# Spreading rstd ahead of the gates: two short-format products in place of one fp32 product, in an eight-core audio tower

## The chip, the cores and the metric

The kernel runs on all 8 NeuronCores of one Trainium2 chip. Each core takes four of the 32 sequences and computes their whole output, with no traffic between cores. The metric is the device time of the slowest core in microseconds (us), so a lower number is better.

## The reference, cut to what matters

The network is a depthwise filter, an attention-like block with a long convolution, and a mixture of experts, with a layer norm ahead of each of the last two:

```python
h = tok(x)
h = h + attn(layernorm(h))
h = h + ffn(layernorm(h))          # this layernorm is the one in question

def layernorm(x, eps=1e-05):
    m = mean(x); v = var(x)
    return (x - m) / sqrt(v + eps)

# ffn: gates = softmax(x @ Wg + bg) over 8 experts, the best 2 of them
#      hidden = relu(x @ W1[e] + b1[e]);  eout = hidden @ W2[e] + b2[e]
#      out = sum of eout, weighted with the normalised gates
```

The second layernorm feeds the gates and the experts.

## The kernel before, in words

A core's four sequences are two tiles `t` of two sequences. A tile is 496 tokens (`TOK`), which lie along the free axis; the 128 features lie on the partitions. The program is written engine by engine: each engine runs its list in the written order and waits on semaphores. No scheduler moves anything.

For tile `t` the layer norm ahead of the gates is a chain that passes between the engines. TensorE (PE) subtracts the mean (`prep_xc`); ScalarE (ACT) squares the result and keeps a copy (`prep_sq`); TensorE sums the squares into four columns of 124 tokens (`prep_var`); ScalarE takes a logarithm and an exponential as a first rstd (ACT's `prep_rstd`), and VectorE (DVE) refines it with four small instructions on 124x4 numbers (its own `prep_rstd`). To multiply by rstd, each token's value must stand on all 128 partitions. For this VectorE writes a diagonal matrix with rstd on it (`spread_diag`, L1146, 124x496 numbers), and TensorE multiplies a matrix of ones with it (`prep_rb`, L659) into the PSUM bank `AT`. The VectorE then multiplies (`prep_xn`, L1310), ScalarE writes the high part of the result (`prep_hi`, L985), and the VectorE the low part (`prep_lo`, L1314).

Most products of this kernel are in a short format of 4-byte numbers, fp32r: an operand is split into a high and a low part, and high by high, high by low and low by high are added (three products each, as L628 to L630 and L761 to L765). The product in `prep_rb` is a plain fp32 product instead.

The chain runs in two places.

- **First place (tile 0)**, in the stretch in which the long convolution of the last sequences ends. TensorE has `inverse(b, k, c)` there, 6 short products each (L628 to L630). `inverse(3, 0, ...)` waits for `y_lo`, the low part of the cosine half of the last sequence's product with the kernel's spectrum, and `inverse(3, 1, ...)` for that of the sine half. GpSimd (POOL) computes both (`low_y`, L399), each out of a sum of the VectorE (L1264) and its high part by ScalarE (`y_high`, L967).
- **Second place (tile 1)**, in the middle of the expert loop. That loop has 32 steps `k` per tile. Step `k` is `up(t, k)` (L761 to L765), then on ScalarE the relu `hid` (L1034) and its high part `hid_hi` (L1040), on the VectorE the low part `hid_lo` (L1445), and three steps later `down` (L783, L784, L810), whose last product takes `hid_lo`. After each expert the VectorE scales the result (L1403), GpSimd adds it (L437), and for the first four experts also splits the second half of the weights (L383, L385).

The order around the change on TensorE is, in the first place and then in the second:

```python
            prep_rb(0)
            inverse(2, 1, MC - 1)
            for c in range(MC):
                inverse(3, 0, c)
...
                        if k == 26:
                            prep_rb(1)
```

On the VectorE the order is `product_sum(3, 0)`, `prep_rstd(0)`, `prep_xn(0)`, `product_sum(3, 1)`, `prep_lo(0)` in the first place; in the second, `prep_rstd(1)` stands ahead of `hid_lo` of step 22 and `prep_xn(1)` ahead of that of step 25.

Of the kernel before, what the change touches and what calls it, by code (L numbers as in the profile page):

```python
# [5 lines left out]
F32 = mybir.dt.float32  # L6
F32R = mybir.dt.float32r
I32 = mybir.dt.int32
U32 = mybir.dt.uint32
ALU = mybir.AluOpType  # L10
# [4 lines left out]
P = 128  # L15
# [3 lines left out]
HALF = LO // 2  # L19
# [3 lines left out]
TOK = NB * LO  # L23
GROUPS = TOK // HALF
# [24 lines left out]
def build(nc, x, start, lagw, uv, uv_first, wo, rows, w1, w2, lag_dft, fwd_parts, inv_parts, out):  # L49
    comb_dram = nc.dram_tensor("comb_dram", [T, NE * GROUPS, HALF], F32).ap()  # L50

    with ExitStack() as ctx:
        def sem(name):
            return ctx.enter_context(nc.semaphore(name))

        def in_sbuf(stack):
            return lambda name, shape, dt=F32: stack.enter_context(nc.sbuf_tensor(name, shape, dt))
# [5 lines left out]
        sb = in_sbuf(ctx)  # L63
# [3 lines left out]
        ident = sb("ident", [P, P])  # L67
        mean_col = sb("mean_col", [P, 1])
        eps_col = sb("eps_col", [P, 1])
        ones = sb("ones", [HALF, P])  # L70
        spread = [sb(f"spread{t}", [HALF + 1, GROUPS, HALF]) for t in range(T)]
        iota_e = sb("iota_e", [P, GROUPS, NE])
        gate_hl = sb("gate_hl", [P, 2, NE], F32R)
        rs_v, rs_l, rs_y, rs_t = (sb(n, [HALF, GROUPS]) for n in ("rs_v", "rs_l", "rs_y", "rs_t"))
# [48 lines left out]
        n_scale = [fb(f"n_scale{l}", [P, LAGS]) for l in range(2)]  # L123
# [77 lines left out]
        consts, picked, iota_done, idx_done = sem("consts"), sem("picked"), sem("iota_done"), sem("idx_done")  # L201
# [30 lines left out]
        rs2_log, rs2_exp, rs2_steps = sem("rs2_log"), sem("rs2_exp"), sem("rs2_steps")  # L232
        spread2, rb2 = sem("spread2"), sem("rb2")
# [15 lines left out]
        AT = bank[7]  # L249
# [67 lines left out]
        def _(pool):  # L317
# [5 lines left out]
            pool.memset(keep_col[:], 1.0).then_inc(consts, 1)  # L323
            pool.memset(first_col[:], 0.0).then_inc(consts, 1)
            pool.memset(spread_mat[:], 1.0).then_inc(consts, 1)
            pool.memset(ones[:], 1.0).then_inc(consts, 1)
            for t in range(T):
                pool.memset(spread[t][:], 1.0).then_inc(consts, 1)
            pool.wait_ge(consts, 7 + T)
# [122 lines left out]
        def _(pe):  # L452
# [6 lines left out]
            def keep_busy(n, at=7, of=busy):  # L459

                for _ in range(n):
# [7 lines left out]
                      start=True, stop=True).then_inc(z_done, 1)  # L469
# [5 lines left out]
            MS, HW = (bank[0], bank[4]), (bank[1], bank[5])  # L475
# [35 lines left out]
            def net_last_scale():  # L511

                pe.wait_ge(consts, 7)
                for q in range(LQ):
                    mm = pe.matmul(MS[0][0:HALF, q:q + 1], n_scale[0][0:1, HALF * q:HALF * q + HALF], ones[0:1, 0:1],
                                   start=True, stop=True)
                mm.then_inc(t_scale_mm, 1)

# [93 lines left out]
            def inverse(b, k, c):  # L612

                t, half = b // NB, b % NB
                if b == 0 and k == 0:

                    if c == 0:
                        pe.wait_ge(inv_in, 16)
                    pe.wait_ge(u_act, 5 + c if 4 + c < T * MC else c + 1)
                if c == 0:  # L620
                    pe.wait_ge(ylo_done, 2 * b + k + 1)
                if t > 0 and half == 0 and k == 0:
                    pe.wait_ge(y_done, MC * (t - 1) + c + 1)
                o = bank[4 + c][:, LO * half:LO * half + LO]
                for m in (2 * k, 2 * k + 1):
                    hi, lo = (inv_hl[:, m, LO * p:LO * p + LO] for p in range(2))
                    yh, yl = y_hi[b % 2][:, m, P * c:P * c + P], y_lo[b % 2][:, m, P * c:P * c + P]
                    pe.matmul(o, yh, hi, start=m == 0, stop=False, skip_group_check=True)  # L628
                    pe.matmul(o, yh, lo, start=False, stop=False, skip_group_check=True)  # L629
                    mm = pe.matmul(o, yl, hi, start=False, stop=m == MF - 1, skip_group_check=True)  # L630
                if k == 1:
                    mm.then_inc(inv_mm, 1)

            def prep_att(t):
                if t == 0:
                    pe.wait_ge(wo_in, 16)
                    pe.wait_ge(u_act, T * MC)
                else:
                    pe.wait_ge(cT_done, t)
                for c in range(MC):  # L640
                    pe.wait_ge(y_done, MC * t + c + 1)
                    mm = pe.matmul(AT[:, 0:TOK], wo_sb[:, c], y_sb[:, c], start=c == 0, stop=c == MC - 1)  # L642
                mm.then_inc(att_done, 1)

            def prep_xc(t):
                pe.wait_ge(h2_done, t + 1)
                pe.matmul(AT[:, 0:TOK], centre[:], h2[t][:], start=True, stop=True).then_inc(xc2_mm, 1)
# [6 lines left out]
                                   start=True, stop=True)  # L654
                mm.then_inc(var2, 1)

            def prep_rb(t):
                pe.wait_ge(spread2, t + 1)
                pe.matmul(AT[:, 0:TOK], ones[:], spread[t][0:HALF].rearrange("p g l -> p (g l)"),  # L659
                          start=True, stop=True).then_inc(rb2, 1)  # L660

            def prep_gate(t):
                pe.wait_ge(hi2, t + 1)
                pe.wait_ge(lo2, t + 1)
                if t == 0:
                    pe.wait_ge(gate_done, 2)
                for q in range(GROUPS):
                    th = hl3[t][:, 0, HALF * q:HALF * q + HALF]
                    tl = hl3[t][:, 1, HALF * q:HALF * q + HALF]
                    o = AT[0:HALF, 2 * NE * q:2 * NE * q + 2 * NE]  # L670
                    pe.matmul(o, th, gate_hl[:].rearrange("p k e -> p (k e)"), start=True, stop=False)
                    mm = pe.matmul(o[:, 0:NE], tl, gate_hl[:, 0], start=False, stop=True)
                mm.then_inc(gate_mm, 1)
# [26 lines left out]
            centred(1)  # L700
            keep_busy(3)
            net_last_scale()
            keep_busy(6)
            spread_rstd(0)
# [32 lines left out]
            inverse(2, 0, MC - 1)  # L737
            for c in range(MC - 1):
                inverse(2, 1, c)
            prep_rb(0)  # L740
            inverse(2, 1, MC - 1)
            for c in range(MC):
                inverse(3, 0, c)

# [68 lines left out]
            for t in range(T):  # L813
                for k in range(NE * FC):
                    if t == 0:
                        if k == 1:
                            prep_gate(0)
                        if 3 <= k < 3 + MC:
                            inverse(3, 1, k - 3)
                        if k == 14:  # L820
                            prep_att(1)
                        if k == 19:
                            prep_xc(1)
                        if k == 22:
                            prep_var(1)
                        if k == 26:
                            prep_rb(1)
                        if k == 30:
                            prep_gate(1)
                    elif k == 3:  # L830
                        prep_turn(1)
                    up(t, k)
                    if t == 0 and k == 4:
                        prep_turn(0)
                    if k >= LAG:
                        down(t, k - LAG)
                    elif t > 0:
                        down(t - 1, NE * FC + k - LAG)
# [224 lines left out]
        def _(dve):  # L1063
# [79 lines left out]
            def spread_diag(t, rstd, done):  # L1143

                diag = ident[0:HALF, 0:HALF].unsqueeze(1).to_broadcast([HALF, GROUPS, HALF])
                dve.tensor_tensor(spread[t][0:HALF], diag, rstd.unsqueeze(2).to_broadcast([HALF, GROUPS, HALF]),  # L1146
                                  ALU.mult).then_inc(done, 1)
# [145 lines left out]

            def prep_rstd(t):

                S = 4
                dve.wait_ge(rs2_exp, t + 1)
                dve.tensor_scalar(rs_v[:], AT[0:HALF, 0:GROUPS], LN_EPS, None, ALU.add).then_inc(rs2_steps, 1)
                dve.tensor_tensor(rs_t[:], rs_y[:], rs_y[:], ALU.mult).then_inc(rs2_steps, 1)
                dve.wait_ge(rs2_steps, S * t + 2)  # L1300
                dve.scalar_tensor_tensor(rs_t[:], rs_t[:], -0.5, rs_v[:], ALU.mult, ALU.mult).then_inc(rs2_steps, 1)
                dve.wait_ge(rs2_steps, S * t + 3)
                dve.scalar_tensor_tensor(rs_y[:], rs_t[:], 1.5, rs_y[:], ALU.add, ALU.mult).then_inc(rs2_steps, 1)
                dve.wait_ge(rs2_steps, S * t + 4)
                spread_diag(t, rs_y[:], spread2)

            def prep_xn(t):
                dve.wait_ge(rb2, t + 1)
# [25 lines left out]
            def prep_comb(t):  # L1334

                S = 8

# [6 lines left out]
                dve.tensor_scalar(es[:], ed[:], 1.0, None, ALU.add).then_inc(route_steps, 1)  # L1344
                dve.wait_ge(route_steps, S * t + 2)
                dve.reciprocal(prob[:, 0], es[:]).then_inc(route_steps, 1)
                dve.wait_ge(route_steps, S * t + 3)
                dve.tensor_tensor(prob[:, 1], ed[:], prob[:, 0], ALU.mult).then_inc(route_steps, 1)
# [192 lines left out]
```

## Time and profile before

| what | value |
|---|---|
| median of 3 runs | 171.2 us (170.77 to 171.9) |
| profiled execution, its own time | 170.91 us |
| its span on the slowest core (core 3) | 169.2 us |
| spans of the eight cores | 168.1 to 169.2 us |
| granted TensorE clock, mean of each core | 0.993 to 1.000 of full speed |
| instructions of the slowest core | 2583 |
| TensorE busy | 161.3 us (95% of the span), 818 matmuls |
| VectorE busy | 129.8 us (77%) |
| ScalarE busy | 124.6 us (74%) |
| GpSimd busy | 74.4 us (44%) |

The profiled execution's own time is 1.7 us more than its span, which is what lies around it. Busy times of TensorE overlap, since matmuls are pipelined: a distance between two starts says more than a duration.

### The profile page before, as it was taken

To read this page: it belongs to the slowest core of one execution; us is meant where nothing else is said; L and a number is where in the kernel's file an instruction comes from. 1 tells how busy PE (TensorE), PEld (TensorE's weight loads), DVE (VectorE), ACT (ScalarE), POOL (GpSimd) and SP (SyncE) were. 2 spreads that over 40 slices of the span, in tenths; PEclk is the share of its full clock that TensorE was granted. 3 is DMA by queue.
4 is the path that set the end of the run, shared out by engine and by line. 5 is a ranking of instruction groups with operands and counts; after the bars stand their busy time and mean duration, and the time that the engine had idled before them with its cause. 6 is when DMAs were issued, how large, how long until landed. Compare 5 with 4: busy or idle time off the path is not lost.

```text
span 169.2 us, 2583 instructions; the slowest of 8 cores (168.1 to 169.2 us)
## 1 busy us (share of the span) xinstructions
PE 161.3 (95%) x818; PEld 132.5 (78%) x818; DVE 129.8 (77%) x269; ACT 124.6 (74%) x226; POOL 74.4 (44%) x72
## 2 busy tenths in 40 slices
PE   7998999999997999999999999899999999999980
PEld 7444888989996798888877878588888888888870
DVE  7979888898998995483893756969887676576783
ACT  3545629999997656668884878687988888888840
POOL 7419530462638574600378276333034321444193
PEclk9999999999999999999999999999999999999998
DMA  6899940089642669944730000000005740000001
GB/s 133 220 274 253 226 137 23 0 192 291 128 71 53 119 150 232 173 81 74 285 125 0 0 0 2 0 0 0 4 4 88 268 187 4 2 0 0 0 0 60
DMA packets 4703, 16.31 MB, mean 96 GB/s; under 512 B 605, under 2 KB 1117, under 8 KB 4434
## 3 DMA queue, kind: packets, MB, share of 16 engines
q1 hardware_dynamic: 3538, 11.54, 24.4%
q0 software_dynamic: 1152, 4.62, 13.9%
q8 instruction: 6, 0.10, 0.2%
q14 instruction: 7, 0.06, 0.1%
HBM read 15.62 MB, written 0.54 MB: 96 GB/s over the span
## 4 chain that ended last, share of the span: by engine, by line
PE 83%; DVE 7%; POOL 3%; ACT 3%; issue 2%; DVEq 0%; POOLq 0%; ACTq 0%
PE ps L761 8%; PE ps L765 8%; PE ps L762 8%; PE ps L810 7%; PE ps L783 7%; PE ps L784 7%; PE ps L628 3%; PE ps L642 3%; PE ps L629 3%; PE ps L630 3%; PE ps L455 3%; PE ps L457 3%; PE ps L456 3%; PE ps L479 3%; PE ps L462 2%
## 5 line engine op out<-in xcount | busy, mean ns | idle before, releaser
L1445 DVE TENSOR_TENSOR hid_lo<-hid,hid_hi 128x496 fp32r<-128x496 f32 x63 | 47.5, 755 | 24.3 <-ACT hid_hi L1040 23.9
L1034 ACT ACTIVATE hid<-ps,start_sb 128x496 f32<-128x496 f32 x64 | 43.2, 676 | 18.2 <-PE ps L765 16.1
L437 POOL TENSOR_TENSOR h<-h,scaled 128x496 f32<-128x496 f32 x15 | 25.5, 1698 | 58.1 <-DVE scaled L1403 58.1
L1040 ACT ACTIVATE hid_hi<-hid 128x496 fp32r<-128x496 f32 x63 | 38.4, 609 | 0.0
L761 PE MATMUL ps<-hl,w_hi 128*128 128x496 f32 x64 | 26.3, 411 | 0.0
L783 PE MATMUL ps<-hid_hi,w_hi 128*128 128x496 f32 (+1 forms) x68 | 25.5, 376 | 0.0
L784 PE MATMUL ps<-hid_hi,w_lo 128*128 128x496 f32 (+1 forms) x68 | 25.4, 374 | 0.0
L765 PE MATMUL ps<-hl,w_hi 128*128 128x496 f32 x64 | 24.8, 388 | 0.0
L762 PE MATMUL ps<-hl,w_lo 128*128 128x496 f32 x64 | 24.7, 386 | 0.0
L810 PE MATMUL ps<-hid_lo,w_hi 128*128 128x496 f32 x60 | 23.3, 388 | 0.6 <-DVE hid_lo L1445 0.6
L628 PE MATMUL ps<-inv_hl,y_hi 124*128 124x248 f32 x48 | 14.4, 300 | 0.9 <-POOL y_lo L399 0.9
L783 PEld LDWEIGHTS ps<-hid_hi,w_hi 128*128 128x128 f32 x68 | 12.8, 188 | 2.3
L784 PEld LDWEIGHTS ps<-hid_hi,w_lo 128*128 128x128 f32 x68 | 12.8, 188 | 2.2
L761 PEld LDWEIGHTS ps<-hl,w_hi 128*128 128x128 f32 x64 | 12.0, 188 | 2.8 <-ACT hid L1034 0.5
L762 PEld LDWEIGHTS ps<-hl,w_lo 128*128 128x128 f32 x64 | 12.1, 188 | 2.6 <-issue 0.7
L765 PEld LDWEIGHTS ps<-hl,w_hi 128*128 128x128 f32 x64 | 12.0, 187 | 2.4
L810 PEld LDWEIGHTS ps<-hid_lo,w_hi 128*128 128x128 f32 x60 | 11.3, 188 | 3.2 <-DVE hid_lo L1445 1.0
L629 PE MATMUL ps<-inv_hl,y_hi 124*128 124x248 f32 x48 | 13.3, 278 | 0.0
L630 PE MATMUL ps<-inv_hl,y_lo 124*128 124x248 f32 x48 | 13.3, 277 | 0.0
L1403 DVE SCALAR_TENSOR_TENSOR scaled<-ps,start_sb,cb 128x496 f32<-128x496 f32 x15 | 10.9, 728 | 0.5 <-DMA cb<-comb_dram 0.4
L628 PEld LDWEIGHTS ps<-inv_hl,y_hi 124*128 124x128 f32 x48 | 9.1, 189 | 1.8 <-POOL y_lo L399 1.1
L399 POOL TENSOR_TENSOR y_lo<-ys,y_hi 124x768 fp32r<-124x768 f32 x4 | 7.6, 1912 | 6.3 <-DVE eo L1231 3.6
(210 smaller groups left out, 328.6 us busy)
## 6 DMA issues: line engine op xcount, KB each, us to landing
cb<-comb_dram SPq DMA_DIRECT2D x8, 496.0 KB, 8.1
w_lo<-w POOLq DMA_DIRECT2D x6, 512.0 KB, 8.1
w_raw<-w SPq DMA_DIRECT2D x4, 512.0 KB, 19.6
w_raw<-w SPq DMA_DIRECT2D x2, 1024.0 KB, 8.9
inv_hl<-inv_parts POOLq DMA_DIRECT2D x1, 961.0 KB, 8.2
xt<-x_t SPq DMA_DIRECT2D x2, 375.0 KB, 6.1
out_t<-h SPq DMA_DIRECT2D x2, 248.0 KB, 5.5
lag_table<-lag_dft SPq DMA_DIRECT2D x1, 480.5 KB
```

Source lines behind the costliest of these rows:

```text
L437: pool.tensor_tensor(h2[t][:], h2[t][:], scaled[e % 2][:], ALU.add).then_inc(added, 1)
L628: pe.matmul(o, yh, hi, start=m == 0, stop=False, skip_group_check=True)
L629: pe.matmul(o, yh, lo, start=False, stop=False, skip_group_check=True)
L761: pe.matmul(o, w1_hi[:, e, w], hl3[t][:, 0], start=True, stop=False)
L762: pe.matmul(o, w1_lo[:, e, w], hl3[t][:, 0], start=False, stop=False)
L765: pe.matmul(o, w1_hi[:, e, w], hl3[t][:, 1], start=False, stop=True).then_inc(up_mm, 1)
L783: pe.matmul(o, w_hi, a, start=f == 0, stop=False)
L784: pe.matmul(o, w_lo, a, start=False, stop=False)
L810: pe.matmul(DOWN[e % 2][:, 0:TOK], w_hi, hid_lo[k % NR][:], start=False, stop=f == FC - 1).then_inc(down_mm, 1)
L1034: act.activation(hid[j % NH][:], bank[k % 2][:, 0:TOK], ACT.Relu, bias=col(C_B1 + k)).then_inc(hid_r, 1)
L1040: act.activation(hid_hi[j % NR][:], hid[j % NH][:], ACT.Copy).then_inc(hid_h, 1)
L1445: dve.tensor_tensor(hid_lo[k % NR][:], hid[j % NH][:], hid_hi[k % NR][:].bitcast(F32), ALU.subtract).then_inc(hid_l, 1)
```

## The change

The diagonal is written twice: once with the high part of rstd (rounded to fp32r) and once with the low part (what the rounding left out). TensorE multiplies the same ones, now typed fp32r, with both and adds them up in PSUM. In the first place the two products stand on either side of `inverse(2, 1, 2)`; in the second they stand together.

```diff
-        ones = sb("ones", [HALF, P])
+        ones = sb("ones", [HALF, P], F32R)
+        spread_hl = sb("spread_hl", [HALF, 2, GROUPS, HALF], F32R)
+        rs_hl = sb("rs_hl", [HALF, 2, GROUPS], F32R)
...
-            def prep_rb(t):
-                pe.wait_ge(spread2, t + 1)
-                pe.matmul(AT[:, 0:TOK], ones[:], spread[t][0:HALF].rearrange("p g l -> p (g l)"),
-                          start=True, stop=True).then_inc(rb2, 1)
+            def prep_rb(t, k):
+                pe.wait_ge(spread2, 2 * t + k + 1)
+                mm = pe.matmul(AT[:, 0:TOK], ones[:], spread_hl[:, k].rearrange("p g l -> p (g l)"),
+                               start=k == 0, stop=k == 1)
+                if k == 1:
+                    mm.then_inc(rb2, 1)
...
-            prep_rb(0)
+            prep_rb(0, 0)
             inverse(2, 1, MC - 1)
+            prep_rb(0, 1)
...
                         if k == 26:
-                            prep_rb(1)
+                            prep_rb(1, 0)
+                            prep_rb(1, 1)
...
-                S = 4
+                S = 6
...
                 dve.wait_ge(rs2_steps, S * t + 4)
-                spread_diag(t, rs_y[:], spread2)
+                dve.tensor_copy(rs_hl[:, 0], rs_y[:]).then_inc(rs2_steps, 1)
+                dve.wait_ge(rs2_steps, S * t + 5)
+                dve.tensor_tensor(rs_hl[:, 1], rs_y[:], rs_hl[:, 0].bitcast(F32), ALU.subtract).then_inc(rs2_steps, 1)
+                if t > 0:
+                    dve.wait_ge(rb2, t)
+                diag = ident[0:HALF, 0:HALF].unsqueeze(1).to_broadcast([HALF, GROUPS, HALF])
+                for k in range(2):
+                    if k == 1:
+                        dve.wait_ge(rs2_steps, S * t + 6)
+                    part = rs_hl[:, k].bitcast(F32).unsqueeze(2).to_broadcast([HALF, GROUPS, HALF])
+                    dve.tensor_tensor(spread_hl[:, k], diag, part, ALU.mult).then_inc(spread2, 1)
```

On TensorE in the first place, before (`AT` appears as `ps`; the row L659 is `prep_rb(0)`):

```order
L630 MATMUL ps<-inv_hl,y_lo 128x248
L659 MATMUL ps<-spread,ones 128x496
L628 MATMUL ps<-inv_hl,y_hi 128x248
L629 MATMUL ps<-inv_hl,y_hi 128x248
L630 MATMUL ps<-inv_hl,y_lo 128x248
L628 MATMUL ps<-inv_hl,y_hi 128x248
L629 MATMUL ps<-inv_hl,y_hi 128x248
L630 MATMUL ps<-inv_hl,y_lo 128x248
L628 MATMUL ps<-inv_hl,y_hi 128x248
```

On TensorE at the same place now (the lines have moved down by two):

```order
L632 MATMUL ps<-inv_hl,y_lo 128x248
L661 MATMUL ps<-spread_hl,ones 128x496
L630 MATMUL ps<-inv_hl,y_hi 128x248
L631 MATMUL ps<-inv_hl,y_hi 128x248
L632 MATMUL ps<-inv_hl,y_lo 128x248
L630 MATMUL ps<-inv_hl,y_hi 128x248
L631 MATMUL ps<-inv_hl,y_hi 128x248
L632 MATMUL ps<-inv_hl,y_lo 128x248
L661 MATMUL ps<-spread_hl,ones 128x496
L630 MATMUL ps<-inv_hl,y_hi 128x248
```

The last product of the spread, on which the VectorE's `sq<-ps,xc` (L1310) waits, has moved behind the six products of `inverse(2, 1, 2)`.

On the VectorE in the second place, before (L1146 is the diagonal, L1445 `hid_lo` of steps 22 and 23):

```order
L1303 SCALAR_TENSOR_TENSOR rs_y<-rs_t,rs_y 124x4
L1146 TENSOR_TENSOR spread<-ident,rs_y 124x496
L1445 TENSOR_TENSOR hid_lo<-hid,hid_hi 128x496 x2
L1403 SCALAR_TENSOR_TENSOR scaled<-ps,start_sb,cb 128x496
L1445 TENSOR_TENSOR hid_lo<-hid,hid_hi 128x496
L1310 TENSOR_TENSOR sq<-ps,xc 128x496
```

On the VectorE at the same place now:

```order
L1309 SCALAR_TENSOR_TENSOR rs_y<-rs_t,rs_y 124x4
L1311 CAST rs_hl<-rs_y 124x4
L1313 TENSOR_TENSOR rs_hl<-rs_y,rs_hl 124x4
L1321 TENSOR_TENSOR spread_hl<-ident,rs_hl 124x496 x2
L1461 TENSOR_TENSOR hid_lo<-hid,hid_hi 128x496 x2
L1419 SCALAR_TENSOR_TENSOR scaled<-ps,start_sb,cb 128x496
L1461 TENSOR_TENSOR hid_lo<-hid,hid_hi 128x496
L1326 TENSOR_TENSOR sq<-ps,xc 128x496
```

Two small instructions and a second diagonal stand ahead of `hid_lo` of step 22 now. The first place has the same four instructions in place of the one diagonal, ahead of `sq<-ps,xc`.

## Rows read from the trace of the kernel before

**Rows 1.** Part 4 of the page: the chain that ended last, by engine.

```profile
PE 83%; DVE 7%; POOL 3%; ACT 3%; issue 2%; DVEq 0%; POOLq 0%; ACTq 0%
```

**Rows 2.** Timeline of TensorE, first place: start us, us, engine, line, operation, idle before.

```profile
63.82 0.28 PE L630 MATMUL ps<-inv_hl,y_lo 124*128 124x248 f32 x1
63.94 1.04 PE L659 MATMUL ps<-spread,ones 124*128 124x496 f32 x2
...
64.94 0.28 PE L629 MATMUL ps<-inv_hl,y_hi 124*128 124x248 f32 x1
...
65.58 0.38 PE L628 MATMUL ps<-inv_hl,y_hi 124*128 124x248 f32 x1
...
67.74 0.39 PE L761 MATMUL ps<-hl,w_hi 128*128 128x496 f32 x1
67.97 0.38 PE L762 MATMUL ps<-hl,w_lo 128*128 128x496 f32 x1
...
70.62 0.28 PE L628 MATMUL ps<-inv_hl,y_hi 124*128 124x248 f32 x1
```

**Rows 3.** Timeline of the VectorE, first place.

```profile
62.49 0.16 DVE L1298 TENSOR_SCALAR rs_v<-ps 124x4 f32<-124x4 f32 x1 [0.24 <-ACT rs_y L981]
62.57 0.15 DVE L1299 TENSOR_TENSOR rs_t<-rs_y 124x4 f32<-124x4 f32 x1
...
62.96 0.16 DVE L1303 SCALAR_TENSOR_TENSOR rs_y<-rs_t,rs_y 124x4 f32<-124x4 f32 x1
63.15 0.67 DVE L1146 TENSOR_TENSOR spread<-ident,rs_y 124x496 f32<-124x496 f32 x1
65.02 0.67 DVE L1310 TENSOR_TENSOR sq<-ps,xc 128x496 f32<-128x496 f32 x1 [1.19 <-PE ps L659]
```

**Rows 4.** Timeline of ScalarE, first place: the high part of the sine half.

```profile
67.30 0.83 ACT L967 ACTIVATE y_hi<-ys 124x768 fp32r<-124x768 f32 x1
```

**Rows 5.** Timeline of GpSimd: `y_lo` of both halves, and one ahead of them.

```profile
56.94 1.84 POOL L399 TENSOR_TENSOR y_lo<-yc,y_hi 124x768 fp32r<-124x768 f32 x1 [2.47 <-ACT y_hi L967]
...
63.34 2.18 POOL L399 TENSOR_TENSOR y_lo<-yc,y_hi 124x768 fp32r<-124x768 f32 x1 [1.04 <-ACT y_hi L967]
...
68.29 2.15 POOL L399 TENSOR_TENSOR y_lo<-ys,y_hi 124x768 fp32r<-124x768 f32 x1
```

**Rows 6.** Timeline of TensorE, second place: the end of step 22's `down`, then step 26.

```profile
108.59 0.49 PE L810 MATMUL ps<-hid_lo,w_hi 128*128 128x496 f32 x1 [0.63 <-DVE hid_lo L1445]
108.91 1.00 PE L659 MATMUL ps<-spread,ones 124*128 124x496 f32 x2
...
109.97 0.38 PE L762 MATMUL ps<-hl,w_lo 128*128 128x496 f32 x1
```

**Rows 7.** Timeline of the VectorE, second place.

```profile
106.08 1.15 DVE L1303 SCALAR_TENSOR_TENSOR rs_y<-rs_t,rs_y 124x4 f32<-124x4 f32 x1
107.27 0.68 DVE L1146 TENSOR_TENSOR spread<-ident,rs_y 124x496 f32<-124x496 f32 x1
107.86 1.25 DVE L1445 TENSOR_TENSOR hid_lo<-hid,hid_hi 128x496 fp32r<-128x496 f32 x2
...
109.84 0.67 DVE L1445 TENSOR_TENSOR hid_lo<-hid,hid_hi 128x496 fp32r<-128x496 f32 x1
```

**Rows 8.** Timeline of GpSimd, second place.

```profile
105.92 1.30 POOL L385 TENSOR_TENSOR w_lo<-w_raw,w_hi 128x512 fp32r<-128x512 f32 x1
109.84 1.80 POOL L437 TENSOR_TENSOR h<-h,scaled 128x496 f32<-128x496 f32 x1 [2.63 <-DVE scaled L1403]
```

**Rows 9.** Core 0, early: a GpSimd and a VectorE instruction that meet.

```profile
19.12 1.81 POOL L364 TENSOR_TENSOR uv_lo<-uv_sb,uv_hi 128x768 fp32r<-128x768 f32 x1
...
19.22 2.24 DVE L1146 TENSOR_TENSOR spread<-ident,rs_y 124x496 f32<-124x496 f32 x1
```

**Rows 10.** Core 3, early: an 8-column GpSimd instruction and VectorE scans beside it.

```profile
15.15 1.84 POOL L356 TENSOR_TENSOR gate_hl<-start_sb,gate_hl 128x8 fp32r<-128x8 f32 x1
...
15.67 1.32 DVE L1131 TENSOR_TENSOR_SCAN sc<-coef,sc,ee 128x247 f32<-128x247 f32 x2
```

More of the change, by code:

```diff
@@ L325, in _ @@
             pool.memset(spread_mat[:], 1.0).then_inc(consts, 1)
-            pool.memset(ones[:], 1.0).then_inc(consts, 1)
+            pool.memset(ones[:].bitcast(F32), 1.0).then_inc(consts, 1)
             for t in range(T):
@@ L514, in net_last_scale @@
                 for q in range(LQ):
-                    mm = pe.matmul(MS[0][0:HALF, q:q + 1], n_scale[0][0:1, HALF * q:HALF * q + HALF], ones[0:1, 0:1],
+                    mm = pe.matmul(MS[0][0:HALF, q:q + 1], n_scale[0][0:1, HALF * q:HALF * q + HALF], ones[0:1, 0:1].bitcast(F32),
                                    start=True, stop=True)
```

## The prediction

> **What bounds the kernel now.** I read the chain that ended last first: TensorE holds 83% of it, the VectorE 7% [rows 1]. So what counts is where TensorE's next product starts later or earlier, and the starts on its timeline are the measure. Then I read both places of the chain on all four engines [rows 2 to 8]. The first place: the VectorE's small instructions run, L1146 ends at 63.82, and TensorE takes the product at 63.94, 0.12 after the product before it, which is the step between any two products there: it did not wait [rows 2, 3]. The second place: TensorE did wait, 0.63 us, for `hid_lo` of step 22, which stands on the VectorE behind the same chain [rows 6, 7]. The third thing to see is a lock between GpSimd and VectorE. In the second place L1303, which takes 0.16 us in the first, takes 1.15, and ends at 107.23, with GpSimd's L385 at 107.22 [rows 3, 7, 8]. Two instructions that both read from SBUF on these two engines don't overlap.
>
> **What TensorE saves.** In the second place 1.38 us lie between the starts of L810 (108.59) and L762 (109.97) [rows 6]. Three things run in them: L810, the fp32 product, L761. A short product of 496 columns takes 0.23 us (67.74 to 67.97) [rows 2]; behind a wait I add 0.10, since the L628 that had waited shows 0.38 us where the others show 0.28 [rows 2]. That leaves 1.38 - 0.33 - 0.23 = 0.82 us for the fp32 product. The first place gives 1.12 (63.82 to 64.94) less two steps of 0.12, so 0.88 [rows 2]. Two short products are 0.46, so each place saves 0.36 to 0.42 us of TensorE.
> The page "FP8 and Floating Point Precision" of the Trainium skill (TensorE Precision Notes) says that true fp32 takes four passes through the array. With four passes of a short product the saving would be two of them, an estimate of 0.46 us a place, and the sum would be 0.1 us lower than the one below.
>
> **What the VectorE pays.** A small instruction that waits for the one before comes 0.19 behind it (62.96 to 63.15), one that doesn't 0.08 (62.49 to 62.57) [rows 3]. A diagonal keeps the VectorE for 0.59 (107.27 to 107.86) [rows 7]. In each place the change adds the cast (0.19), the subtraction (0.08, the diagonal behind it has no wait of its own) and one diagonal (0.59): 0.86 us. Its wait for `rb2` was met long ago. The trace has no cast of 124x4 by itself; it may be a little faster than 0.16 us, or blocked by GpSimd, and that bound is a rival below.
>
> **The second place.** `hid_lo` of step 22 is queued behind the chain, so its end moves by 0.86, and TensorE's L810 with it: it had waited already. GpSimd is idle there from 107.22 to 109.84 [rows 8], so nothing blocks the added instructions. TensorE then gets back 0.37. Net: **+0.49 us**. Behind it the VectorE is 0.5 us later against TensorE than before. I cost that at nothing: the next `hid_lo` that matters stands at 109.84 and is used a whole step later [rows 7]; without that cover the 0.37 would be lost again.
>
> **The first place.** The cast would start at 63.15, the subtraction at 63.34, the first diagonal at 63.42 (to 64.09), the second at 64.01 (to 64.68). TensorE waits for the first until 64.15, runs it (0.33) and the six products of `inverse(2, 1, 2)` (0.12 each) until 65.20, then the second, whose result is there 0.39 later, at 65.6. The VectorE's L1310 moves from 65.02 to 65.6, so **0.6** later. Two things hang on it.
> (a) The queue of TensorE behind it goes on with `inverse(3, 0)` at 65.58, since that had waited for the cosine half of `y_lo`, which GpSimd ended at 65.52 [rows 2, 5]. This wait takes the whole saving of the first place.
> (b) ScalarE's queue (high part of the norm, two weight copies, then `y_high` of the sine half at 67.30 [rows 4]) moves by 0.6, and GpSimd's `y_lo` of that half ends at 71.04, not 70.44. TensorE wanted it at 70.62 [rows 2, 5].
> Now the lock decides. `y_lo` of the cosine half started at 63.34 and took 2.18, where the free one took 1.84: it was held for 0.34 by the diagonal of L1146 [rows 3, 5]. With the change, the VectorE's subtraction and GpSimd's `y_lo` start in the same hundredth, 63.34. A tie is in the trace: at 109.84 `hid_lo` and L437 started together; `hid_lo` took its undisturbed 0.67, and GpSimd waited [rows 7, 8]. So the subtraction goes first. The two diagonals follow without a gap, and in that case the VectorE doesn't let go: an 8-column GpSimd instruction waited from 15.15 to 16.99 through scans that ran back to back [rows 10]. So `y_lo` is held until the second diagonal is done, 0.86 later than before, and ends at 66.38. `inverse(3, 0)` starts at 66.44: **+0.86 us**. TensorE then comes to `inverse(3, 1)` at 71.48, after 71.04, so (b) is hidden by (a).
>
> **The sum.** 0.86 + 0.49 = 1.35 us. On the profiled execution's own 170.91 that makes 172.3; the median of the runs shown is 0.3 higher, so 171.2 + 1.35 gives **172.6 us**, 0.8% more. A measurement of this kernel can tell about 1% (1.7 us) from no change.
>
> **Rivals.**
> *GpSimd first (slower by more than 1%).* One mechanism, in the first place. If `y_lo` gets the lock before the subtraction, or between it and the diagonals, it keeps it for its 1.84 us, to 65.2 or 65.3. A lead of 0.10 us suffices: L364 with that lead made L1146 take 2.24 in place of 0.67 [rows 9]. It decides from a lead between 0 and 0.10 us, and the forecast has it at 0 to 0.01. Then the first diagonal ends at 65.8, TensorE waits for it from 63.94 to 65.85, `inverse(3, 0)` starts at 65.85 + 0.33 + 0.72 + 0.23 = 67.1 (+1.55), and L1310 at 67.3 (+2.3). Through (b) the second `y_lo` ends at 72.7, and TensorE starts on it at 72.8 in place of 70.62: +2.2. With the second place 2.7: **173.9 us**.
> The page "SBUF — State Buffer" of the Trainium skill (Who interferes with whom) says that whoever issues first gets the shared pair for the whole instruction and the other fully blocks. If the pair is free again after each instruction, GpSimd would come in right behind the subtraction, and the rival's time would result. The 15.15 row speaks against that for gapless instructions [rows 10]; none shows it for one as short as the subtraction.
> *No holding.* If the added diagonal doesn't hold `y_lo` at all, (a) costs nothing and (b) shows: TensorE waits until 71.1 in place of 70.62, +0.48. With the second place 1.0: **172.2 us**. Against it stands the 0.34 of the row at 63.34.
> *The small instructions miss GpSimd (no slower than before).* In the second place 1.0 us of L1303 is blocking by GpSimd's split of the weights [rows 7, 8]. If the delays of the first place moved the two engines against each other so that they no longer meet, it would return, and the sum would be 1.35 - 1.0 = 0.35: 171.6 us, and with no holding 1.0 - 1.0: **171.2 us**. It decides if the chain comes some 1.3 us later against GpSimd (the length of L385), or GpSimd is done that much earlier. Against it: both hang on TensorE's steps in the same loop, so a delay ahead of the loop moves both.
> *The short products aren't short.* If TensorE still ran two passes for each, the second place would pay 0.86 + 0.82 = 1.7 us, and in the first the spread's result would come 0.9 later, which (b) turns into 0.4 beyond the 0.86. Together 3.0: **174.2 us**. L761 is written in the same way and takes 0.23, so this is unlikely.
>
> **How the numbers follow.** VectorE first, as forecast: 0.48. Its own range is 172.1 to 173.1, by 0.1 for each of the two TensorE prices and 0.2 each for what the cast and the start of the wait leave open. GpSimd first: 0.30. No holding: 0.13. Small instructions miss GpSimd: 0.06. Products not short: 0.03. The range that leaves at most 2 in 10 out reaches from below "no holding" to above "GpSimd first": **171.7 to 174.2 us**. Slower by over 1% means above 172.9: GpSimd first, the not-short case and the upper part of the forecast's own range (0.05), together 0.38. Faster by over 1% has no case of its own, 0.02 for what I don't see. Within 1%: 0.60.
>
> **What would show it.** L659's rows (now L661) become four of about 0.39 us with 0.23 to the next. In the second place L810 (now L815) shows an idle time of 1.5 in place of 0.63, and 1.0 us lie between its start and that of L762 (now L767), where 1.38 did. In the first place the cosine `y_lo` takes about 3.0 us, with the subtraction at its usual 0.16. If the subtraction takes 1.8 or more, or the first diagonal does, GpSimd was first. If `y_lo` takes 2.2, nothing was held. L1303 at 0.16 in the second place would mean the meeting is gone. The prediction is wrong if TensorE has slack that I don't see behind either place.

## The result and the profile after

The changed kernel takes 174.9 us (median of three runs, 174.6 to 175.67), the kernel before 171.1 us beside it. The ratio is 1.0224, 95% interval 1.0194 to 1.0253: slower by 3.8 us (3.3 to 4.3), where 1.35 was forecast, and above the range. A fourth run of the changed kernel, of 180.59 us, was disturbed and is in none of these numbers. The profiled execution took 175.67 us, 170.9 us on its quickest core and 173.9 on its slowest, core 3; before they were 168.1 and 169.2.

**First place.** The timelines of core 3 after the change, one fence for each engine; they answer to [rows 2 to 5]. The product of the spread is now L661, the cast L1311, the subtraction L1313, the diagonals L1321, `y_lo` L401.

```profile
63.65 0.16 DVE L1304 TENSOR_SCALAR rs_v<-ps 124x4 f32<-124x4 f32 x1 [0.24 <-ACT rs_y L987]
...
64.12 0.16 DVE L1309 SCALAR_TENSOR_TENSOR rs_y<-rs_t,rs_y 124x4 f32<-124x4 f32 x1
64.31 0.17 DVE L1311 CAST rs_hl<-rs_y 124x4 fp32r<-124x4 f32 x1
64.52 1.82 DVE L1313 TENSOR_TENSOR rs_hl<-rs_y,rs_hl 124x4 fp32r<-124x4 f32 x1
66.26 1.25 DVE L1321 TENSOR_TENSOR spread_hl<-ident,rs_hl 124x496 fp32r<-124x496 f32 x2
68.42 0.68 DVE L1326 TENSOR_TENSOR sq<-ps,xc 128x496 f32<-128x496 f32 x1 [0.92 <-PE ps L661]
```

```profile
64.50 1.81 POOL L401 TENSOR_TENSOR y_lo<-yc,y_hi 124x768 fp32r<-124x768 f32 x1 [1.04 <-ACT y_hi L973]
...
71.69 2.15 POOL L401 TENSOR_TENSOR y_lo<-ys,y_hi 124x768 fp32r<-124x768 f32 x1
```

```profile
64.97 0.28 PE L632 MATMUL ps<-inv_hl,y_lo 124*128 124x248 f32 x1
66.97 0.50 PE L661 MATMUL ps<-spread_hl,ones 124*128 124x496 f32 x1 [1.73 <-DVE spread_hl L1321]
...
68.00 0.39 PE L661 MATMUL ps<-spread_hl,ones 124*128 124x496 f32 x1
68.22 0.28 PE L630 MATMUL ps<-inv_hl,y_hi 124*128 124x248 f32 x1
...
73.90 0.38 PE L630 MATMUL ps<-inv_hl,y_hi 124*128 124x248 f32 x1 [0.53 <-POOL y_lo L401]
```

GpSimd issued `y_lo` at 64.50, the VectorE its subtraction of 124x4 at 64.52. The subtraction takes 1.82 us in place of 0.16: it ends with `y_lo`. TensorE waits 1.73 us for the first diagonal, and again 0.53 us for the second `y_lo`. On all eight cores GpSimd leads by 0.01 or 0.02 us. From the start of L1304 to `cT` (the turned gates, L1377) lie 14.05 to 14.12 us on cores 0 to 5, where 11.82 to 11.87 lay before: **+2.2 us**.

**Second place.** TensorE, then the VectorE, core 3; they answer to [rows 6, 7].

```profile
112.96 0.49 PE L815 MATMUL ps<-hid_lo,w_hi 128*128 128x496 f32 x1 [1.49 <-DVE hid_lo L1461]
113.29 0.62 PE L661 MATMUL ps<-spread_hl,ones 124*128 124x496 f32 x2
...
113.97 0.39 PE L767 MATMUL ps<-hl,w_lo 128*128 128x496 f32 x1
```

```profile
109.60 1.15 DVE L1309 SCALAR_TENSOR_TENSOR rs_y<-rs_t,rs_y 124x4 f32<-124x4 f32 x1
110.78 0.17 DVE L1311 CAST rs_hl<-rs_y 124x4 fp32r<-124x4 f32 x1
110.98 0.16 DVE L1313 TENSOR_TENSOR rs_hl<-rs_y,rs_hl 124x4 fp32r<-124x4 f32 x1
111.06 1.25 DVE L1321 TENSOR_TENSOR spread_hl<-ident,rs_hl 124x496 fp32r<-124x496 f32 x2
112.24 1.25 DVE L1461 TENSOR_TENSOR hid_lo<-hid,hid_hi 128x496 fp32r<-128x496 f32 x2
```

L815 waits 1.49 us where L810 waited 0.63, and from it to the second product of step 26 lie 1.01 us where 1.38 lay: 0.86 - 0.37 = **+0.49 us**, the forecast's number.

**A third loss** stands behind both: a core's first scaling in tile 1 waits for the spread of the gates over the partitions (`cb`), and TensorE for the scaling. The queue of SyncE, core 3, before and then after:

```profile
125.15 0.32 SPq L303 DMA_DIRECT2D comb_dram<-cT  x1
126.58 2.24 SPq L298 DMA_DIRECT2D cb<-comb_dram  x4
```

```profile
129.17 0.32 SPq L305 DMA_DIRECT2D comb_dram<-cT  x1
131.42 2.47 SPq L300 DMA_DIRECT2D cb<-comb_dram  x4
```

SyncE stores the 15.5 KB of `cT` and loads `cb` when the store has landed: 1.43 us later before, 2.25 after. The DMA queues of core 3 in the 1.4 us from the store's issue, before and then after (packets, MB, share):

```profile
q1 hardware_dynamic: 48, 0.02, 4.8%
```

```profile
q1 hardware_dynamic: 46, 0.02, 4.2%
q14 instruction: 1, 0.01, 2.1%
```

After the change a packet of instructions moves together with the store. Four cores of the changed kernel then take 8.6 to 9.2 us from `cT` to that scaling, the other four 7.4 to 7.7; before, all eight take 7.4 to 8.15.

**A fourth** shows on cores 6 and 7. Three stretches of TensorE on core 6 after the change (us, busy, granted clock, DMA share, GB/s):

```profile
65.00:66.00 1.00, 1.00 (x8) 0.98 1.00 188
66.00:67.00 1.00, 1.00 (x6) 0.50 1.08 213
...
70.00:75.00 5.00, 5.00 (x33) 1.00 0.64 108
```

One us after TensorE runs again (64.96, behind a wait of 1.72 us) the granted clock falls from 2.4 to 1.2 GHz and stays there until 69.4; the products of 248 columns come every 0.21 us in place of 0.12. There `cT` comes 14.80 us after L1304, 0.7 more than on the other cores.

**How core 3 comes to its 4.7 us more.** 1.16 of them stand before the first place begins: L1304 starts at 63.65, where L1298 started at 62.49 [rows 3], behind a wait of TensorE for a transfer of weights:

```profile
PE ps L487 <- DMA lagw_sb<-lagw: 2.1, 1, 2.1
```

From there to the store of `comb_dram` lie 65.52 us in place of 62.66, 2.86 more: 2.24 to the first `cT`, which is the first place, and 0.62 from the first `cT` to the second, in which the second place lies. The last 0.7 come behind the store. Over all eight cores the stretch between the two `cT` takes 50.97 to 51.16 us after the change and 50.38 to 50.55 before, 0.6 more in the mean.

### The profile page after: what moved, and what is told of

It is laid out like the page before. It is cut to its first block, busy times and chain, and to the rows that moved or that the text cites. A ratio compares the mean times of both kernels' runs of the same rounds, so it can differ in the third digit from the quotient of the medians.

```text
span 173.9 us, 2589 instructions; the slowest of 8 cores (170.9 to 173.9 us)
## 1 busy us (share of the span) xinstructions
PE 161.1 (93%) x818; PEld 132.4 (76%) x818; DVE 135.1 (78%) x275; ACT 124.3 (71%) x226; POOL 72.5 (42%) x72
## 4 chain that ended last, share of the span: by engine, by line
PE 74%; DVE 9%; POOL 5%; ACT 4%; DMA 4%; issue 3%; SPq 0%; DVEq 0%; POOLq 0%; ACTq 0%
PE ps L815 7%; PE ps L788 7%; PE ps L766 7%; PE ps L770 7%; PE ps L789 7%; PE ps L767 7%; DMA lagw_sb<-lagw 4%; PE ps L644 3%; PE ps L457 3%; PE ps L459 2%; PE ps L458 2%; PE ps L630 2%; POOL y_lo L401 2%; PE ps L631 2%; PE ps L632 2%
## 5 line engine op out<-in xcount | busy, mean ns | idle before, releaser
L815 PE MATMUL ps<-hid_lo,w_hi 128*128 128x496 f32 x60 | 23.5, 392 | 1.5 <-DVE hid_lo L1461 1.5
L815 PEld LDWEIGHTS ps<-hid_lo,w_hi 128*128 128x128 f32 x60 | 11.3, 188 | 4.8 <-DVE hid_lo L1461 2.6
L631 PE MATMUL ps<-inv_hl,y_hi 124*128 124x248 f32 x48 | 13.3, 277 | 0.0
L401 POOL TENSOR_TENSOR y_lo<-ys,y_hi 124x768 fp32r<-124x768 f32 x4 | 7.7, 1914 | 6.3 <-DVE eo L1237 3.7
```

The costliest lines, as they stand in the source:

```text
L815: pe.matmul(DOWN[e % 2][:, 0:TOK], w_hi, hid_lo[k % NR][:], start=False, stop=f == FC - 1).then_inc(down_mm, 1)
```

## The experiments

**Which place costs what.** The change in tile 0 alone, and in tile 1 alone:

```
SHORT = (True, False)    # e1; (False, True) in e2
...
if not SHORT[t]:
    spread_diag(t, rs_y[:], spread2)
    return
```

> The change in the first place alone (tile 0); the second place keeps the plain fp32 product. Theory A (GpSimd's y_lo takes the lock a hundredth ahead of the subtraction): the subtraction takes 1.8 us, and the start of inverse(3, 1) moves by 2.2 us against the product of the spread, so 2.2 us in all: 173.3. Theory B (the recorded forecast, VectorE first) would give 0.9: 172.0. If the rest of the measured loss (4.2 us, of which A and the second place explain 2.7) belongs to the first place too, this kernel loses 3 or more: above 174.2.

> The change in the second place alone (tile 1); the first keeps one plain fp32 product in its old place. Expected from the sum of the prediction: 0.86 us more on the VectorE, 0.37 less on TensorE, net +0.5: 171.6. If the second place is what delays the broadcast of tile 1's gates (the cb transfer, on which the VectorE's first scaling of tile 1 waits up to 1.7 us in the changed kernel), this kernel shows that wait too and loses 1.5 or more.

Measured: 174.84 us, ratio 1.0155 (1.0118 to 1.0192), and 172.54 us, 1.003 (1.0008 to 1.0051), about +2.7 and +0.5 us. The second place is as forecast. In the first, +2.2 us stand in the trace (14.06 to 14.09 us from the first small instruction to `cT`) on three cores, and about 3.0 (14.80 to 14.83) on the five whose clock fell. The kernel with both places lost 3.8 us, which is 0.6 more than the sum of these two.

**Who gets the lock.** GpSimd waits for the subtraction, so that the VectorE certainly has that behind it:

```
+            pool.wait_ge(rs2_steps, 6)
             low_y(3, 0)
```

> The changed kernel, with one wait added: GpSimd starts y_lo of the last cosine half only when the VectorE's subtraction is done, so the VectorE surely has the lock first. Theory A: the subtraction is back at 0.16 us, y_lo is held until the second diagonal is done and takes about 0.9 more than in the kernel before, and the first place costs 0.9 in place of 2.2; against the changed kernel 1.3 us better, against before +1.4 by the mechanism: 172.5, or up to 174 with what the changed kernel loses beyond its mechanism. If GpSimd gets the lock between the subtraction and the diagonals (the hold isn't kept over short instructions), the first diagonal takes 2 us or more and nothing is gained: 175.

Measured: 175.09 us, ratio 1.017 (1.0138 to 1.0201). VectorE, GpSimd and TensorE of core 0:

```profile
64.59 0.16 DVE L1314 TENSOR_TENSOR rs_hl<-rs_y,rs_hl 124x4 fp32r<-124x4 f32 x1
64.67 2.88 DVE L1322 TENSOR_TENSOR spread_hl<-ident,rs_hl 124x496 fp32r<-124x496 f32 x2
```

```profile
64.84 2.18 POOL L401 TENSOR_TENSOR y_lo<-yc,y_hi 124x768 fp32r<-124x768 f32 x1 [1.43 <-DVE rs_hl L1314]
```

```profile
65.39 0.49 PE L662 MATMUL ps<-spread_hl,ones 124*128 124x496 f32 x1
67.61 0.49 PE L662 MATMUL ps<-spread_hl,ones 124*128 124x496 f32 x1 [1.03 <-DVE spread_hl L1322]
```

The subtraction is free, and still the place costs 1.85 us: `y_lo`, held by the first diagonal, comes in between the two, and the second waits for it.

The kernel before, timed against itself:

> The kernel before against itself, for a trace of it on this chip and for the noise: ratio 1.00. Its first scaling of tile 1 waits 0 to 0.7 us for the cb transfer, and its slowest core is about 1 us above its fastest. If on this chip these are 1.5 us and 2 to 3 us, the extra of the changed kernel belongs to the chip and the day, not to the change.

171.84 us, ratio 0.9995 (0.9972 to 1.0017).

**Does a gap let GpSimd in?** A wait stood between the diagonals. Without it:

```
+                dve.wait_ge(rs2_steps, S * t + 6)
                 for k in range(2):
-                    if k == 1:
-                        dve.wait_ge(rs2_steps, S * t + 6)
```

> The changed kernel with two waits placed otherwise: GpSimd's cosine half of y_lo waits for the subtraction (as in the kernel in which GpSimd waits), and the VectorE's wait for the subtraction stands ahead of the first diagonal, so that nothing stands between the two diagonals. Theory A (VectorE keeps the lock over instructions that follow each other with no wait between them, as the forecast assumed): if the first diagonal goes ahead, the two take 1.25 us together, and y_lo, released at the same moment, takes about 3.1 us and ends some 1.3 + 1.84 us after the subtraction. Theory B (the pair is free after every instruction): GpSimd comes in between the two, which then take about 2.9 us together, and y_lo ends about 2.2 us after its release; or GpSimd, released at the same moment, starts even ahead of the first diagonal, y_lo takes 1.84 us and the first diagonal is late by that much. One look, at the rows of the first place; the time itself would be 173.1 under A and 175 under B.

Its profiled execution took 174.97 us; there is no ratio. VectorE and GpSimd of core 0:

```profile
62.90 2.89 DVE L1321 TENSOR_TENSOR spread_hl<-ident,rs_hl 124x496 fp32r<-124x496 f32 x2
```

```profile
62.95 2.30 POOL L401 TENSOR_TENSOR y_lo<-yc,y_hi 124x768 fp32r<-124x768 f32 x1 [1.31 <-DVE rs_hl L1314]
```

Theory A falls: with nothing between them the diagonals still take 2.89 us. GpSimd waits for the one that runs (2.30 - 1.81 = 0.5 us) and goes ahead of the next. The page "SBUF — State Buffer" of the Trainium skill (Who interferes with whom) calls the port pair that the two engines share "an exclusive lock", says that a `tensor_tensor` with both inputs in SBUF contends with GpSimd's reads, and gives the pair, of the VectorE's two-port modes, to the first issuer "for the whole instruction". The 2.88 and 2.89 us agree that it is for one instruction and no longer.

**The forecast's order by force.** GpSimd waits for both diagonals:

```
+            pool.wait_ge(spread2, 2)
             low_y(3, 0)
```

> The changed kernel, and GpSimd's cosine half of y_lo waits until both diagonals of the first place are written. This makes by force the order that the forecast had assumed to come about by itself. Theory (the first place costs +2.2 us only because y_lo comes ahead of the VectorE's subtraction or between the diagonals): the subtraction takes 0.16 us, the diagonals 1.25 together, y_lo 1.84 undisturbed from about 65.9 to 67.7, and TensorE's inverse(3, 0) starts +0.9 to +1.0 us against the kernel before; with the second place +0.49 the ratio to the kernel before is 1.008 to 1.009, about 1.3 to 1.6 us. Rival (TensorE is late by 2 us in the first place for another reason, such as the low product or ScalarE's queue): 1.015 and more, as the changed kernel.

Measured: 173.43 us, ratio 1.0141 (1.0108 to 1.0174). The order came about (subtraction 0.16, diagonals 1.25, `y_lo` 1.81), and TensorE takes L631 of `inverse(3, 0)` 4.15 us after the first small instruction in place of 3.09: +1.06. That with the second place's 0.49 is a ratio of 1.009, and 1.0141 was measured. So a loss was left that is in neither place. All eight cores took 2.2 to 2.5 us for the store of `comb_dram`, and seven waited 0.42 to 1.58 us for `cb`.

**Is the second place's wait worth anything?** The VectorE's chain one step later (step 23) and the spread at step 27, in the kernel before, and then in the one with short products in tile 1 alone:

```
-                        if k == 22:
+                        if k == 23:
                             prep_rstd(1)
```

> The kernel before, with the VectorE's chain for rstd of tile 1 one step later (at step 23 in place of 22) and TensorE's spread of it at step 27 in place of 26; no short products. It measures what the 0.63 us wait of the second place is worth. Theory (hid_lo of step 22 is late only since it is queued behind the chain): the idle time of L810 goes, and the time falls by 0.5 to 0.7 us, ratio 0.996. Rival (GpSimd's split of the weights, which holds the chain for 1.0 us now, then holds hid_lo instead, and the chain and the spread come late at step 27): no gain, ratio 1.000 to 1.003.

> Short products in the second place alone (tile 1), with the VectorE's chain one step later (step 23) and TensorE's spread at step 27: hid_lo of step 22 is no longer queued behind the chain. In the kernel before this move alone gained nothing (ratio 1.000), as GpSimd's split then held hid_lo. Theory (with the longer chain off hid_lo's path TensorE keeps the 0.4 us that the short products save): the second place costs -0.4 to -0.6 us against the kernel before, ratio 0.996 to 0.998. Rival (the 0.86 us that the VectorE spends more comes back as a wait at hid_lo of step 23 or at the second product): 1.000 to 1.003.

Measured: 170.93 us, ratio 1.0001 (0.9975 to 1.0026), and 171.38 us, 1.0007 (0.9984 to 1.0029). TensorE's wait in the latter, and the VectorE's `hid_lo` of step 22, core 0:

```profile
110.19 0.49 PE L823 MATMUL ps<-hid_lo,w_hi 128*128 128x496 f32 x1 [1.07 <-DVE hid_lo L1472]
```

```profile
105.85 1.59 DVE L1472 TENSOR_TENSOR hid_lo<-hid,hid_hi 128x496 fp32r<-128x496 f32 x1 [0.78 <-ACT hid_hi L1054]
```

GpSimd's split of the weights now blocks `hid_lo` of step 22 (1.59 us in place of 0.68), and the wait comes back one step later. With the short products it is 1.07 us, where it was 1.49, and the rival holds. In the kernel before it is 0.21, where it was 0.63, and the stretch between the two `cT` takes 50.19 to 50.25 us in place of 50.38 to 50.55. So that wait was worth some 0.3 us, which the measured ratio (0.9975 to 1.0026) is too wide to show. Neither kernel is measurably quicker than the kernel before.

**The changed kernel again:**

> The changed kernel once more, unchanged, beside the others on the same chip. The two places explain +2.7 us (2.2 in the first, 0.5 in the second); the measured difference was 4.1 us. Theory (a part of the loss that is not steady: the slowest core also waits for the cb transfer and for a transfer of lag weights, and a core whose TensorE clock falls after the long wait of the first place): the ratio lies between 1.016 and 1.026, the fastest cores show +2.7 us, and the slowest carry one of these on top. Rival (the two places explain all, and the first measurement had other noise): 1.015 to 1.017.

175.56 us, ratio 1.0288 (1.0221 to 1.0356). The store takes 2.2 to 2.5 us on all eight cores.

**What slows the store?** By now five profiles with the change in both tiles (the changed kernel twice, three variants of it) showed 2.2 to 2.5 us on all 40 cores, and five without it, or with it in one tile, 1.4 to 1.7 on their 40. Six memsets of an unused element were added on the VectorE, in idle time of tile 0, to the changed kernel and to the kernel before:

```
+                        if k in (17, 18):
+                            for i in range(3):
+                                n = 3 * (17, 18).index(k) + i
+                                if n > 0:
+                                    dve.wait_ge(spare_done, n)
+                                dve.memset(spare[:, n:n + 1], 0.0).then_inc(spare_done, 1)
```

> The changed kernel, and six single-element memsets of an unused tile on the VectorE at steps 17 and 18 of tile 0, where it waits for ScalarE anyway. They do nothing, they only move every later VectorE instruction six places down its instruction stream. In every kernel with the change in both tiles (32 cores in four profiles) the store of comb_dram in tile 1 took 2.2 to 2.5 us to land, and in every one without it or with it in one tile alone (40 cores in five profiles) 1.4 to 1.7; and only in the former does a packet of the instruction queue (q14) run in the same quarter of a us as that store; it comes earlier the more instructions the VectorE has ahead. Theory (this packet is a block of VectorE code, fetched at a place counted in instructions, and it delays the store's landing by 0.9 us, with the cb transfer and the slowest core behind it): the packet moves ahead of cT, the store takes 1.4 us again, and the time falls by 0.5 to 0.9 us against the changed kernel, to a ratio of about 1.018. Rival (the store is slow for another reason that goes with the change, such as what runs on the other queues): 2.3 us still, and the time of the changed kernel.

> The kernel before with the same six memsets, which is as many VectorE instructions and waits as the change adds in both tiles, without any of its work. Theory (code position): the instruction packet comes to lie beside the store of comb_dram in tile 1, as in the changed kernel, the store takes 2.2 to 2.5 us, the cb transfer comes 0.9 us later, and the slowest core loses 0.3 to 0.9 us: ratio 1.002 to 1.005. Rival (something else of the change slows the store): 1.4 us, ratio 1.000.

Measured: changed and padded 174.06 us, ratio 1.0173 (1.0149 to 1.0197), store 1.4 us on all eight cores; before and padded **172.31 us, 1.007 (1.004 to 1.0099)**, store 2.2 to 2.5 us on all eight. Of the latter, core 4: the memsets (which cost nothing where they stand: the stretch between the two `cT` takes 50.4 to 50.5 us, as before), SyncE's queue, the DMA queues in the 1.4 us from the store's issue, and the scaling:

```profile
96.80 0.31 DVE L1429 MEMSET spare<- 1x1 f32 x3
97.53 0.96 DVE L1453 TENSOR_TENSOR hid_lo<-hid,hid_hi 128x496 fp32r<-128x496 f32 x1 [0.42 <-ACT hid_hi L1042]
...
134.17 0.73 DVE L1405 SCALAR_TENSOR_TENSOR scaled<-ps,start_sb,cb 128x496 f32<-128x496 f32 x1 [1.86 <-DMA cb<-comb_dram]
```

```profile
125.12 0.32 SPq L305 DMA_DIRECT2D comb_dram<-cT  x1
127.67 2.52 SPq L300 DMA_DIRECT2D cb<-comb_dram  x4
```

```profile
q1 hardware_dynamic: 45, 0.01, 5.0%
q14 instruction: 1, 0.01, 1.4%
```

Six memsets that do nothing slow the kernel before by 0.7%, and the same six bring the changed kernel down from the 1.0224 and 1.0288 of its two measurements to 1.0173. (These three were not measured side by side, but each beside the kernel before, and the intervals of the first and the last just touch.)

Where the packet starts, against the store's issue, on the eight cores of each profile:

| kernel | VectorE instructions more | packet starts | store lands after |
|---|---|---|---|
| before | 0 | 7.2 to 9.5 us behind | 1.4 us |
| change in tile 0 alone | 3 | 2.4 to 3.6 behind | 1.4 to 1.7 |
| change in tile 1 alone | 3 | 2.3 to 3.9 behind | 1.4 |
| changed | 6 | 0.9 to 1.0 behind | 2.2 to 2.5 |
| before, padded | 6 | 0.9 to 1.2 behind | 2.2 to 2.5 |
| changed and padded | 12 | 1.6 to 1.9 ahead | 1.4 |

The page "Runtime: NRT & Kernel Launch" of the Trainium skill (Instruction fetch mechanics) says that an engine's instructions are refilled in blocks over a DMA queue while it runs, at a cost "mostly hidden". That the packet moves with instructions of the VectorE alone agrees; that it is hidden doesn't, if a short transfer on which the end depends meets it.

**Both undone.** The padding and GpSimd's wait for both diagonals, together in the changed kernel:

> The changed kernel with both extra causes taken away: GpSimd's cosine y_lo waits for the two diagonals of the first place (the order that the forecast had assumed), and the six memsets move the VectorE's code block away from the store of comb_dram. Theory (the order on the lock and the place of the code block are all that lies between the forecast and the measured time): what is left is the forecast's own sum, with the first place at the +1.06 us that it takes in this order and the second at +0.49, 1.55 us or a ratio of 1.009 (1.007 to 1.011); the store takes 1.4 us. Rival (something else in the changed kernel costs time, such as the longer chain of ScalarE or transfers that meet): 1.013 or more.

Measured: **172.63 us, ratio 1.0079 (1.0045 to 1.0113)** from twelve runs. That is within what was expected (1.007 to 1.011); the same order without the padding had 1.0141. On core 2, L633 of `inverse(3, 0)` comes 4.16 us after the first small instruction (62.90) and the store takes 1.4 us, and no clock falls on any core in this place.

```profile
67.06 0.38 PE L633 MATMUL ps<-inv_hl,y_hi 124*128 124x248 f32 x1 [1.09 <-POOL y_lo L403]
```

## Why the prediction was wrong, step by step

- **TensorE's saving, 0.36 to 0.42 us a place: right.** L661 to the next takes 0.22 us, 0.34 behind a wait; the second place gave back 0.37.
- **The VectorE's 0.86 us a place: right** where nothing blocks it. In the second place `hid_lo` comes 1.46 us after the cast (110.78 to 112.24), where it came 0.59 after the diagonal. In the first place the step from the cast to the subtraction is 0.20 to 0.21 us, not 0.19.
- **The second place, +0.49: right**, in the trace at L815 and by itself on the chip (ratio 1.003). The whole stretch between the two `cT` grew by 0.6 us in the changed kernel and by 0.35 in the last one above, so a tenth or two on either side of 0.49 is not accounted for.
- **"So the subtraction goes first": failed.** The forecast had both engines in the same hundredth and gave the lock to the VectorE after the tie at 109.84. The longer step behind the cast was enough to put GpSimd ahead by 0.01 to 0.02 us, and it took all. Two rounded durations were added to decide an order that hangs on less than their rounding; that place had no likeliest order.
- **"In that case the VectorE doesn't let go": failed, and this one decided.** Had the subtraction gone first, the place would have cost 1.85 us anyway, since GpSimd comes in between two VectorE instructions, gap or none. The wait of 15.15 [rows 10] was read as a hold over many instructions. For the scans the trace of the kernel before bears that out: on cores 1, 4, 5 and 7 too the same GpSimd instruction, which takes 0.33 us where nothing holds it, ends with the last of them. Core 1:

```profile
14.77 1.18 POOL L356 TENSOR_TENSOR gate_hl<-start_sb,gate_hl 128x8 fp32r<-128x8 f32 x1
```

```profile
14.63 1.32 DVE L1131 TENSOR_TENSOR_SCAN sc<-coef,sc,ee 128x247 f32<-128x247 f32 x2
```

What failed is the step from scans to the diagonals. Why the one holds and the other doesn't stays open, as no run changed the scans.
- **"Two instructions that both read from SBUF on these two engines don't overlap": too wide.** The VectorE instructions that are shown held, L1303, the subtraction and the diagonals, have two inputs in SBUF. L1249, with one input in PSUM and one in SBUF, was not: core 3 before, two of them from 57.84 on, a length of 0.95 us each with GpSimd or without, beside GpSimd's `y_lo` of 56.94, which takes its free 1.84 [rows 5]:

```profile
57.84 1.82 DVE L1249 TENSOR_TENSOR pr<-ps,spec 124x768 f32<-124x768 f32 x2 [0.33 <-PE ps L457]
```

- **The rival "GpSimd first" was the case that happened**, and it named both branches. It had TensorE's first short product 1.91 us later than the fp32 product (measured 1.88: 66.97, where 65.09 was due), and +2.2 us for the place by way of the second `y_lo` (measured +2.2). Its sum of 2.7 us is what the quickest core shows (170.9 for 168.1, +2.8). Its 173.9 us is still 1.0 below the measured 174.9.
- **+0.86 for the order assumed: near.** By force it measured +1.06, and with the packet of instructions out of the way the whole kernel took 172.63 us. The forecast's arithmetic was about right for an order that the chip doesn't choose. That 172.63 meets the forecast 172.6 so closely is in part luck: 1.06 in place of 0.86 in the first place, 0.35 in place of 0.49 between the two `cT`.
- **What lies beyond the two places was put at nothing in every case: failed.** The quickest core loses 2.8 us, the time 3.8 (4.9 in the second measurement, 1.0288). The packet of instructions costs 0.9 us of the store's landing, and up to that much at the scaling. By the pairs with and without padding it is worth 0.5% to 1.2% (1.0224 and 1.0288 against 1.0173; 1.007 against 1; 1.0141 against 1.0079), some 0.9 to 2 us. The fallen clock costs 0.7 us on the cores where it shows. Not explained: why it falls on some cores only after one and the same wait, and how one packet of instructions holds back the landing of a store whose own packets are not slower. Core 3's wait for the lag weights, 2.1 us, is the longest on record, but waits of 0.9 to 1.4 us for them stand in kernels without short products too, and no run ties it to the change.

## What to carry to other kernels

A long GpSimd instruction that reads SBUF can cost nearly its full length at the next VectorE instruction with two inputs there, however small that one is: here 1.66 us at the subtraction and 1.6 at a diagonal, of a GpSimd instruction of 1.81. Look for the place where the GpSimd instruction becomes ready, and don't put one more small VectorE step on the critical path there. An order that hangs on hundredths of a us is two cases with two sums, not one. And before a difference of half a per cent is put down to what an edit does, move the code by a few idle instructions: here that alone cost 0.7%, where the whole change cost 0.3% in the second place.

## What the runs showed of the hardware

- A 124x4 subtraction took 1.82 us in place of 0.16 behind a GpSimd instruction issued 0.02 us ahead of it; two diagonals of 0.67 us, issued back to back, took 2.89 with a GpSimd instruction in between. A VectorE instruction of 124x768 with one input in PSUM and one in SBUF took its usual 0.95 us beside a GpSimd instruction, which took its free 1.84.
- The landing of a 15.5 KB store took 2.2 to 2.5 us on all 48 cores of the six profiles in which a packet of instructions starts 0.9 to 1.2 us behind the store's issue, and 1.4 to 1.7 on all 64 cores of the eight others; six one-element memsets on the VectorE put the packet there or took it away.
- After the wait of 1.73 us in the first place TensorE's granted clock fell to 1.2 GHz, for 3.4 us on core 6 of the changed kernel, on 13 of 32 cores in four profiles; in the four whose longest wait there is 1.0 to 1.1 us, on none of 32.
